# Packed tables for the first layer's routed rows, group 0's results weighed on chip, and slot biases added per tile

## The chip, the cores and the metric

One NeuronCore of a Trainium2 chip runs the whole program in one launch. The metric is device time in microseconds (us), the median of several executions. TensorE is PE, VectorE is DVE, ScalarE is ACT, GpSimd is POOL, and SyncE is SP, which only issues DMAs here.

## The reference

`x` is 4 x 1024 rows of 256 floats. Four steps, each added to `x`: a memory built from the normalized rows and a context, a feed-forward layer with eight routed experts and one shared one, an attention over 64 context rows, and a second expert layer. The change touches the second step, called the first layer below:

```python
shared = silu(X @ sW1 + sb1) @ sW2 + sb2
logits = einsum('btd,ed->bte', X, routing_W) + expert_bias
activation = sqrt(softplus(logits))
top_vals, top_idx = top_k(activation, 2)
combine = sum(one_hot(top_idx, 8) * top_vals[..., None], axis=-2)
hdn = silu(einsum('nd,edh->enh', Xf, rW1) + rb1[:, None, :])
y = einsum('enh,ehd->end', hdn, rW2) + rb2[:, None, :]
routed = einsum('ne,end->nd', cf, y)
return shared + routed          # added to x
```

## The kernel before

The 4096 rows lie in SBUF as 32 tiles of 128 rows in `X`, their normalized form in `N0`. The first layer works in two groups of 16 tiles, each of four quads (four tiles). A group goes through these stages.

- `scores`: PE transposes a quad's normalized rows (L753), ACT and DVE copy the halves to SBUF (L1155, L1576), PE forms the eight scores of each row, ACT takes them out, and PE turns them (L761).
- `choose`: DVE takes the two best experts of each row (L1633 to L1638), PE counts ranks by two matmuls (`ranks`), and `places` on DVE makes from these the slot of each row: 40 slots of 128 rows a group, every slot with one expert. An expert's rows fill whole slots, so up to 127 rows of its last slot are empty. DVE then forms the weights (L1649 to L1653), and counts `rout` up for POOL.
- `send_rows`: POOL scatters the rows into a DRAM table by indirect DMA (L528), first choice and second choice, 16 tiles each, the weight as column 256 of 260. Since a row of `N0` has one weight column, the second choice waits half by half until the first has left, copies its weights in (L542), drains and goes on. SP has filled the table with zeros before (L347 for group 0, 5.2 MB; L360 for group 1, eight pieces of 650 KB).
- `routed`: 40 slots. SP loads a slot's 128 rows into one of eight `fx` buffers (L385), six slots ahead. PE transposes (L836), DVE copies the expert's first weights `fw` by a register (L1673) and the rows `fxT` (L1675), PE multiplies (up), ACT makes silu `fh` (L1201), PE multiplies (down) and adds the expert's bias by a one-row matmul of `b2p` with ones, ACT scales by the weight column to `fy` (L1207), and SP stores `fy` to a results table (L393).
- `shared`: for each quad PE up, ACT silu, PE down with a one-row bias matmul for each tile, ACT eviction `ysh` (L1186); DVE adds it to `X` (L1661).
- `collect`: POOL reads each row's two results back from DRAM by indirect DMAs that add into `X` (L553), one for each tile and choice. Those of group 0 stand between the two routed stages and run during `routed(1)`; those of group 1 come after it, into the attention.

Every engine has its own stream of instructions in the order in which the code is written, and semaphores join them. PE's order is `scores(0)`, the rest of the context's keys and values, `ranks(0)`, the folded weights for the attention (`fold`), `shared(0)`, `scores(1)`, `ranks(1)`, `routed(0)`, `shared(1)`, `routed(1)`. DVE's is the memory's norm and sum for the first half of the rows (L1553, L1569), `scores(0)`, `choose(0)`, the same for the second half, `choose(1)`, and then the slots with the shared sums between them. POOL's is `send_rows(0)`, `send_rows(1)`, `collect` of group 0. The biases `b2p` are kept as two rows (high and low part, L1230 on ACT and L1543 on DVE), made before `scores(0)`. The helper that issues matmuls has L657 for all of them.

Of the kernel before, what the change touches and what calls it, by code (L numbers as in the profile page):

```python
# [36 lines left out]
P = 128  # L37
# [42 lines left out]
XB, YB = 8, 4  # L80
# [8 lines left out]
def build(nc, x, ctx_in, conv_w, conv_b, rout_w, rout_b, sw1, sb1, sw2, sb2, rw1, rb1, rw2, rb2,  # L89
          wq, bq, wk, bk, wv, bv, wo, bo, wr, w1, w2, w3, out):  # L90
    st = ExitStack()
    with st:
# [15 lines left out]
        ones_r = ones[:, :].bitcast(F32R)  # L108
# [21 lines left out]
        hot = hot2[:, 0, :]  # L130
        sp_x, sp_e, sp_r = (sb(n, [P, 2, LT]) for n in ("sp_x", "sp_e", "sp_r"))
# [10 lines left out]
        eid = sb("eid", [P, LA], I32)  # L142
        e_f, left, first_open = (sb(n, [P, E]) for n in ("e_f", "left", "first_open"))
# [7 lines left out]
        minus = sb("minus", [P, 1])  # L151

# [19 lines left out]
        N0 = sb("N0", [P, TILES, XW], stack=s1)  # L172
# [14 lines left out]
        hsh = [cu[:, k, :, :].rearrange("p a n -> p (a n)") for k in range(2)]  # L187
        xT4 = sb("xT4", [P, LQ, DC, QN], stack=s1)
        b2_raw = [[convw_sb[r:r + 1, :, :, :].rearrange("p k c n -> p (k c) n"), CT[r:r + 1, 0:1, :]] for r in (0, 32)]
        sw1_sb = sb("sw1_sb", [P, DC, H0], stack=s1)  # L190
        sw2_sb = sb("sw2_sb", [P, D], stack=s1)
        b2p = sb("b2p", [P, E9, D], F32R, s1)
# [11 lines left out]
        sb("under_w", [P, 4096 - XB * XW - 2 * DC * P - 2 * W1 - 2 * P - YB * D - 2 * QT * D + 2048 + 1952], stack=s2)  # L204
# [10 lines left out]
        def pieces(v, k):  # L215
# [38 lines left out]

        XS = nc.dram_tensor("xs_dram", [LA * P, XW], F32).ap()
# [7 lines left out]
        names = """consts ctx_in u_in x_in0 x_in1 x_in2 x_in3 s_in0 s_in1 s_in2 s_in3 wq_in kvo_in w_in0 w_in1 w_in2 w_in3 w_hi w_lo cols_in rest_in cw_in l1_in zeroed0 zeroed1  # L263
            u_norm q_cs
            pre_t pre_ts wqt_p wqt_sb k_p k_sb v_p v_sb a_p vw_p st_sb st_out00 st_out01 st_out02 st_out10 st_out11 st_out12 st_out20 st_out21 st_out22 st_out30 st_out31 st_out32
            b2_in b2_hi b2_lo b2_zero sw_in rw_in
            l_sa l_sb l_sc2 l_nr l_tp l_xa l_xd l_lg l_lt l_tn l_ev l_su l_hs l_sy l_xu
            f_tp f_xt f_h f_hs f_y f_ys
            l_ga l_gb
# [38 lines left out]
        def _(sp):  # L308
# [7 lines left out]
            def memory_rows(b):  # L316

                t0, k = b * BT, S // RATE
                sp.dma_start(N0[:, t0:t0 + 4, 0:D],
                             x[b, k:k + CONV, :].rearrange("(t p) d -> p t d", p=P)).then_inc(s[f"s_in{b}"], 16)  # L320
                sp.dma_start(N0[:, t0 + 4:t0 + 7, 0:D],
                             x[b, CONV + S:T - S, :].rearrange("(t p) d -> p t d", p=P)).then_inc(s[f"s_in{b}"], 16)
                sp.dma_start(N0[0:S, t0 + 7, 0:D], x[b, T - S:T, :]).then_inc(s[f"s_in{b}"], 16)
                sp.dma_start(N0[S:P, t0 + 7, 0:D], ctx_in[b]).then_inc(s[f"s_in{b}"], 16)

# [9 lines left out]
            zeros = zero4[:, :].rearrange("p (a d) -> p a d", a=1)  # L335
            rows_of = [XS[LS * P * g:LS * P * (g + 1), :].rearrange("(p r) d -> p r d", p=P) for g in range(LG)]
            k = LS // PAIRS
# [4 lines left out]
            for routed_, shared_ in b2_raw:  # L342
                sp.dma_start(routed_, rb2.rearrange("(a e) n -> a e n", a=1)).then_inc(s["b2_in"], 16)
                sp.dma_start(shared_, sb2.rearrange("(a e n) -> a e n", a=1, e=1)).then_inc(s["b2_in"], 16)
            for b in (2, 3):
                x_rows(b)
            sp.dma_start(rows_of[0], zeros.to_broadcast([P, LS, XW])).then_inc(s["zeroed0"], 16)  # L347
            sp.dma_start(sw1_sb[:, :, :], sw1.rearrange("(c p) h -> p c h", p=P)).then_inc(s["sw_in"], 16)
            sp.dma_start(sw2_sb[:, :], sw2).then_inc(s["sw_in"], 16)
            for j in range(PAIRS):  # L350
# [9 lines left out]
                sp.dma_start(rows_of[1][:, k * j:k * j + k, :], zeros.to_broadcast([P, k, XW])).then_inc(s["zeroed1"], 16)  # L360
# [51 lines left out]
            for b in range(1, NB):  # L412
# [8 lines left out]
                if b == 1:  # L421
                    sp.wait_ge(s["consts"], 4)
# [26 lines left out]
            for i in (0, 2):  # L449
                sp.wait_ge(s["m_add"], QUADS - 3 + i // 2)  # L450
                for k in range(2):
                    sp.dma_start(late_ym(i, k), late_rows(i, k)).then_inc(s[f"z_in{i}"], 16)
# [7 lines left out]
        def _(po):  # L460
# [27 lines left out]
            po.memset(b2p[:, :, :].bitcast(F32), 0.0)  # L488
            po.drain()
            po.sem_inc(s["b2_zero"], 1)  # L490
# [8 lines left out]
            po.memset(N0[:, :, D:XW], 0.0)  # L499
# [18 lines left out]
            po.sem_inc(s["consts"], 1)  # L518

# [5 lines left out]
            def send(k, t0, t1, done):  # L525

                for t in range(t0, t1):
                    po.indirect_dma_start(  # L528
                        XS, bass.IndirectOffsetOnAxis(ap=slot[k][:, t:t + 1], axis=0),
                        N0[:, t, :], None).then_inc(s[done], 16)  # L530

            def send_rows(g):

                po.wait_ge(s[f"zeroed{g}"], 16 * (1, PAIRS)[g])
                po.wait_ge(s["rout"], g + 1)
                half = LT // 2
                parts = [(LT * g, "l_sa"), (LT * g + half, "l_sb")]
                for t, done in parts:
                    send(0, t, t + half, done)
                for t, done in parts:  # L540
                    po.wait_ge(s[done], 16 * half * (g + 1))
# [882 lines left out]
        def _(ve):  # L1424
# [165 lines left out]
            def places(n, cols, prefix, totals, tot_, inc_, cm, heads, base, nslots, at, t0, done):  # L1590
# [32 lines left out]
                if done:  # L1623
                    ve.sem_inc(s[done], 1)
# [547 lines left out]
```

## Time and profile before

| what | value |
|---|---|
| median of 3 runs | 900.37 us (893.63 to 902.42) |
| profiled execution: time, span | 900.61 us, 898.8 us |
| mean granted TensorE clock in it | 0.951 |
| busy share of PE, DVE, ACT, POOL | 87%, 60%, 53%, 46% |

The span runs from the first to the last instruction in the trace. Busy shares are means over stages that differ: the first layer ends at about 297 us, attention follows, and the second expert layer takes the rest. Only the first is changed. In the rows a time is counted from the span's start, and "[2.95 <-ACT xT L1155]" means that the engine stood idle for 2.95 us and that ACT's write of `xT` ended it; "issue" means that nothing the trace shows was waited for.

### The profile page before, as it was taken

Reading aid. Unit: us, or ns where it says so; the run is one execution under the profiler, and the core shown is the slowest. Engines: PE = TensorE matmul, PEld = TensorE weight load, DVE = VectorE, ACT = ScalarE, POOL = GpSimd, SP = SyncE. Lnnn points to the kernel's source line nnn. Section 1 sums busy time; section 2 is a strip of 40 time slices with the busy share of each in tenths; the row PEclk is TensorE's granted clock in tenths of the full one; section 3 lists DMA queues with packets and bytes.
Section 4 is the critical chain, followed back from the end, with each engine's and each line's share of the span. In section 5 each row is a group of like instructions: output and inputs, shape, how many; then the busy total and the mean of one; then the engine's idle time right before and its main releaser. Section 6 shows DMA issues by size and latency. Waiting matters only on the chain.

```text
span 898.8 us, 16504 instructions
## 1 busy us (share of the span) xinstructions
PE 784.7 (87%) x4534; PEld 680.0 (76%) x4534; DVE 540.7 (60%) x1428; ACT 472.6 (53%) x1321; POOL 417.0 (46%) x380
## 2 busy tenths in 40 slices
PE   3889983999889599999999897798999999999991
PEld 1636642886778388898989787687988999999991
DVE  5847827552455379889998988547333334355452
ACT  1458642554455477777877687542323333334330
POOL 2201645653764098888554368503773222222221
PEclk9899996999999789999999999599999999999997
DMA  8899983886798763373440412642442222365524
GB/s 260 284 292 339 322 288 122 258 261 178 156 219 198 256 139 83 62 176 82 129 116 1 141 49 73 213 132 72 137 132 87 72 66 67 96 188 181 183 95 158
DMA packets 122114, 143.01 MB, mean 159 GB/s; under 512 B 10391, under 2 KB 113612, under 8 KB 121004
## 3 DMA queue, kind: packets, MB, share of 16 engines
q1 hardware_dynamic: 90520, 92.03, 34.9%
q0 software_dynamic: 19856, 38.88, 15.9%
q10 hardware_dynamic: 11654, 11.05, 3.8%
q8 instruction: 44, 0.72, 0.4%
q14 instruction: 40, 0.33, 0.1%
HBM read 71.28 MB, written 70.65 MB: 158 GB/s over the span
## 4 chain that ended last, share of the span: by engine, by line
PE 47%; DVE 16%; POOL 8%; issue 8%; ACT 8%; DVEq 7%; DMA 5%; SPq 1%; POOLq 0%; ACTq 0%
PE psum L657 27%; POOL xs_dram L602 6%; ACT pr L1290 5%; PE psum L1010 4%; PE psum L1015 4%; PE psum L1011 4%; DVE nmx L1965 3%; DVE sm L1970 2%; PE psum L1024 2%; DVEq L1971 2%; DMA fx<-xs_dram 2%; PE psum L836 2%; PE psum L996 1%; DVEq L1734 1%; DMA X<-in_x_dram 1%
## 5 line engine op out<-in xcount | busy, mean ns | idle before, releaser
L615 POOL DMA_INDIRECT yk_dram<-ys,L x71 | 69.2, 974 | 194.8 <-ACT ys L1374 187.7
L1290 ACT ACTIVATE pr<-psum,nmx 128x64 f32<-128x64 f32 x512 | 108.5, 362 | 45.1 <-DVE nmx L1965 45.1
L2085 DVE TENSOR_TENSOR hs<-psum,hs 128x384 f32<-128x384 f32 x71 | 39.7, 560 | 148.3 <-PE psum L1015 122.5
L553 POOL DMA_INDIRECT X<-yl_dram,slots_y x64 | 101.3, 1583 | 38.0 <-issue 15.1
L1010 PE MATMUL psum<-whi,xTh 128*128 x284 | 109.9, 387 | 2.7 <-ACT xTh L1362 2.7
L657 PE MATMUL psum<-w_sb,cz 128*128 x426 | 105.2, 384 | 5.2 <-ACT ys L1374 5.2
L528 POOL DMA_INDIRECT xs_dram<-N,slots x64 | 64.3, 1005 | 97.2 <-DVEq L1654 56.9
L1011 PE MATMUL psum<-wlo,xTh 128*128 x284 | 96.4, 339 | 0.0
L595 POOL TENSOR_TENSOR pr<-pr,sm 128x1024 f32<-128x1024 f32 x32 | 62.4, 1950 | 71.3 <-DVE sm L1972 70.9
L657 PEld LDWEIGHTS psum<-w_sb,cz 128*128 128x128 f32 x426 | 76.0, 192 | 13.9 <-issue 6.3
L602 POOL DMA_INDIRECT xs_dram<-N,slots x64 | 68.4, 1069 | 18.8 <-issue 18.8
L1015 PE MATMUL psum<-whi,xTl 128*128 x284 | 73.9, 341 | 3.6 <-DVE xTl L2103 3.6
L1374 ACT ACTIVATE ys<-psum,wcol 128x256 f32<-128x256 f32 x71 | 33.7, 475 | 65.5 <-PE psum L657 54.1
L1361 ACT ACTIVATE wcol<-xs 128x1 f32<-128x1 f32 x71 | 20.9, 295 | 78.1 <-PE psum L996 78.1
L657 PE MATMUL psum<-rw_sb,fh 128*128 x160 | 54.7, 424 | 8.4 <-issue 4.2
L1368 ACT ACTIVATE hs<-psum 128x384 f32<-128x384 f32 x71 | 34.9, 492 | 48.4 <-PE psum L1015 43.5
L1010 PEld LDWEIGHTS psum<-whi,xTh 128*128 128x128 f32 x284 | 54.2, 191 | 6.0 <-issue 4.3
L1207 ACT ACTIVATE fy<-psum,fx 128x256 f32<-128x256 f32 x80 | 38.0, 475 | 35.5 <-PE psum L657 35.5
L1011 PEld LDWEIGHTS psum<-wlo,xTh 128*128 128x128 f32 x284 | 54.3, 191 | 1.8
L1015 PEld LDWEIGHTS psum<-whi,xTl 128*128 128x128 f32 x284 | 51.6, 190 | 5.3 <-DVE xTl L2103 5.2
L657 PE MATMUL psum<-fxT,fw 128*128 128x128 f32 x320 | 50.9, 283 | 4.4 <-DVE fxT L1675 4.3
L657 PE MATMUL psum<-b2p,ones 128*128 (+1 forms) x112 | 53.1, 474 | 0.0
(328 smaller groups left out, 1891.3 us busy)
## 6 DMA issues: line engine op xcount, KB each, us to landing
fx<-xs_dram SPq DMA_DIRECT2D x80, 130.0 KB, 3.4
xs_dram<-fill SPq DMA_DIRECT2D x4, 2600.0 KB, 17.7
yl_dram<-fy SPq DMA_DIRECT2D x80, 128.0 KB
xs<-xs_dram SPq DMA_DIRECT2D x71, 130.0 KB, 2.1
wlo<-in_L_ffn_W_dram SPq DMA_DIRECT2D x4, 1536.0 KB, 9.6
ym<-yk_dram ACTq DMA_DIRECT2D x12, 512.0 KB, 5.1
xs_dram<-cz SPq DMA_DIRECT2D x1, 5200.0 KB, 28.5
xs_dram<-cz SPq DMA_DIRECT2D x8, 650.0 KB, 7.0
```

Source lines behind the costliest of these rows:

```text
L528: po.indirect_dma_start(XS, bass.IndirectOffsetOnAxis(ap=slot[k][:, t:t + 1], axis=0), N0[:, t, :], None).then_inc(s[done], 16)
L553: po.indirect_dma_start(X[:, t, :], None, YL[b // 2], bass.IndirectOffsetOnAxis(ap=slot_y[k][:, t:t + 1], axis=0), compute_op=ALU.add).the ...
L595: po.tensor_tensor(v, v, sm[n % 2][:, :].rearrange("p (a b) -> p a b", b=1).to_broadcast([P, NHEAD, S]), ALU.mult).then_inc(s["a_pn"], 1)
L602: po.indirect_dma_start(XS1, bass.IndirectOffsetOnAxis(ap=slot[k][:, t:t + 1], axis=0), Nw[:, t, part], None).then_inc(s[f"sc{k + 1}"], 16)
L615: po.indirect_dma_start(YK, bass.IndirectOffsetOnAxis(ap=yid[:, j:j + 1], axis=0), ys[j % YB], None).then_inc(s[f"y_out{j % YB}"], 16)
L657: return nc.tensor.matmul(o, l, r, start=start, stop=stop)
L1010: nc.tensor.matmul(o, xTh[b][:, c, :], wh[c], start=c == 0, stop=False)
L1011: nc.tensor.matmul(o, xTh[b][:, c, :], wl[c], start=False, stop=False)
L1015: last = nc.tensor.matmul(o, xTl[b][:, c, :], wh[c], start=False, stop=c == DC - 1)
L1207: act(fy[j % YB], bank[(7, 5)[j % 2]][:, 0:D], ACT.Copy, scale=fx[j % XB][:, D:D + 1]).then_inc(s["f_ys"], 1)
L1290: last = act(pr[b][:, S * h:S * h + S], bank[2 * b + h // 8][:, S * (h % 8):S * (h % 8) + S], ACT.Exp, bias=nmx[:, h:h + 1])
L2085: tt(hs[j % 2], bank[4 + j % 2][:, 0:H1], hs[j % 2], ALU.mult).then_inc(s["e_hg"], 1)
```

## The change

1. **Packed tables.** Each group has a table of its own, 4096 rows and a tail of 128 zero rows; the fills at L347 and L360 are gone. Rows of an expert follow those of the one before without a gap. DVE works out for each slot the row `wst[j]` at which it begins, and SP reads that number from SBUF into a register before each load. What stands in a slot behind an expert's last row are rows of the next expert, whose results nobody fetches. Results keep their 128-row slots.
2. **Group 0 is weighed after its results.** Its rows are 256 wide and carry no weight, so its 32 scatters follow one another. ACT evicts `fy` without weights for it. POOL fetches results into six buffers `gy` (`fetch`), DVE adds `weight * gy` to `X` (`gathered`): for pieces 0 to 4 ahead of `routed(1)`, for pieces 5 to 15 in slots 5 to 15 of it, for the even ones of 16 to 31 in slots 16 to 30. The odd ones are weighed and added by POOL itself (`weigh`). Group 1 keeps weights in its rows and its adding DMAs.
3. **Biases per tile.** The one-row bias matmuls go. DVE builds a matrix of weights by row and expert (`combined`), PE transposes it, and one matmul a tile in `shared_down` adds weights times biases to the shared result (the sum of `sb2` is in it).
4. **Order.** `choose` ends with the slots and counts `rout` up there; `counts`, `windows`, `results`, `row_scale` and `combined` are what is left of it. For group 0 they follow at once, for group 1 they stand in slots 4, 7, 10, 13 and 16 of `routed(0)`. POOL's scatters of group 1 wait for `l_ws`, which `row_scale(1)` counts up in slot 13. PE's `shared(0)` is split: four `shared_up` before `scores(1)`, four `shared_down` behind it.

The core of the diff:

```diff
+XC = [nc.dram_tensor(f"xc_dram{g}", [ROWS_L + P, (D, XW)[g]], F32).ap() for g in range(LG)]
...
-            sp.dma_start(rows_of[0], zeros.to_broadcast([P, LS, XW])).then_inc(s["zeroed0"], 16)
...
-                sp.dma_start(rows_of[1][:, k * j:k * j + k, :], zeros.to_broadcast([P, k, XW])).then_inc(s["zeroed1"], 16)
...
             def routed_rows(g):
-                for done in ("l_sa", "l_sb"):
-                    sp.wait_ge(s[done], 8 * LT * (g + 1))
-                sp.wait_ge(s["l_sc2"], 16 * LT * (g + 1))
+                sp.wait_ge(s["l_ws"], g + 1)
+                if g:
+                    sp.wait_ge(s["l_s1"], 16 * LT)
...
                 def load(j):
+                    row = sp.value_load(wst[0:1, j:j + 1], min_val=0, max_val=ROWS_L)
                     if j >= XB:
                         sp.wait_ge(s["f_ys"], j - XB + 1)
-                    sp.dma_start(fx[j % XB], XS[j * P:j * P + P, :]).then_inc(s[f"xs_in{j % XB}"], 16)
+                    sp.dma_start(fx[j % XB][:, 0:(D, XW)[g]], XC[g][bass.ds(row, P), :]).then_inc(s[f"xs_in{j % XB}"], 16)
...
+            def fetch(i):
+                k, t = place(i)
+                po.indirect_dma_start(
+                    gy[i % GB], None, YL[0], bass.IndirectOffsetOnAxis(ap=slot_y[k][:, t:t + 1], axis=0)).then_inc(s[f"l_g{i % GB}"], 16)
+            def weigh(i):
+                k, t = place(i)
+                po.wait_ge(s[f"l_g{i % GB}"], 16 * (i // GB + 1))
+                po.tensor_scalar(gy[i % GB], gy[i % GB], wl[:, k, t:t + 1], None, ALU.mult)
+                po.drain()
+                po.tensor_tensor(X[:, t, :], X[:, t, :], gy[i % GB], ALU.add).then_inc(s["l_pa"], 1)
+                po.drain()
...
-            for b in range(2):
-                for k in range(2):
-                    collect(b, k, b * BT, b * BT + BT)
+            for i in range(4 * BT + 2):
+                if i > 2 * BT + 2 and i % 2:
+                    weigh(i - 2)
+                if i < 4 * BT:
+                    if i >= GB and (i < 2 * BT + GB or i % 2 == 0):
+                        po.wait_ge(s["l_ad"], added(i - GB))
+                    fetch(i)
...
+            def gathered(i):
+                k, t = place(i)
+                ve.wait_ge(s[f"l_g{i % GB}"], 16 * (i // GB + 1))
+                stt(X[:, t, :], gy[i % GB], wl[:, k, t:t + 1], X[:, t, :], ALU.mult, ALU.add).then_inc(s["l_ad"], 1)
...
             choose(0)
+            bias_low()
+            counts(0)
+            windows(0)
+            results(0)
+            row_scale(0)
+            combined(0)
             memory_norm(1)
...
+                    if j == 4:
+                        counts(1)
+                    if j == 7:
+                        windows(1)
+                    if j == 10:
+                        results(1)
+                    if j == 13:
+                        row_scale(1)
+                    if j == 16:
+                        combined(1)
...
+                    if g and 5 <= i < 16:
+                        gathered(i)
+                    if g and 16 <= i < 32 and i % 2 == 0:
+                        gathered(i)
```

On PE, around the ranks of group 1, the program before goes from the turned scores (L761) to the ranks (L657 with `M`) and straight to the transposes of the first routed slot (L836):

```order
L761 MATMUL psum<-ident,convw_sb 128x8 x3
L657 MATMUL psum<-M,upper 128x128 [waits r_m]
L657 MATMUL psum<-M,ones_b 128x128
L836 MATMUL psum<-ident,fx 128x128 [waits xs_in0,l_ev,rw_in]
L836 MATMUL psum<-ident,fx 128x128
```

Now (the helper's line is L720, `cT` the transposed matrix of weights, `b2w` the biases, and `cu` and `U` hold silu's results) the same place reads:

```order
L720 MATMUL psum<-sw_sb,cu 128x256
L720 MATMUL psum<-b2w,cT 128x256
L720 MATMUL psum<-M,upper 128x128 [waits r_m]
L720 MATMUL psum<-M,ones_b 128x128
L720 MATMUL psum<-sw_sb,U 128x256 [waits l_ev,l_hs,c_sb]
L720 MATMUL psum<-b2w,cT 128x256
```

So the shared results of group 0 came in between: two quads ahead of the ranks, two behind them and ahead of the first slot.

On SP, in the middle of `routed(0)`, a store and a load took turns:

```order
L393 DMA yl_dram<-fy 128x256 [waits f_ys]
L385 DMA fx<-xs_dram 128x260
L393 DMA yl_dram<-fy 128x256 [waits f_ys]
L385 DMA fx<-xs_dram 128x260 [waits f_ys]
L393 DMA yl_dram<-fy 128x256 [waits f_ys]
```

Now each load has the read of its row number (`wst`) ahead of it, with three register instructions:

```order
L423 DMA yl_dram<-fy 128x256 [waits f_ys]
L412 TENSOR_LOAD wst
L412 ISA x2
L415 ISA [waits f_ys]
L415 DMA fx<-xc_dram 128x256
L423 DMA yl_dram<-fy 128x256 [waits f_ys]
```

The read stands behind the store of a slot, which waits for ACT's eviction, so that a round of SP holds a store, a read and a load in a row.

On POOL, behind `routed(0)`, the results of group 0 were 32 adding DMAs, here as far as the second choice of the second batch:

```order
L553 DMA X<-yl_dram,slots_y 128x256 [waits ys_out2,ys_out1,ys_out3,ys_out0,l_xu]
L553 DMA X<-yl_dram,slots_y 128x256 x7
L553 DMA X<-yl_dram,slots_y 128x256 [waits l_ga]
L553 DMA X<-yl_dram,slots_y 128x256 x15
L553 DMA X<-yl_dram,slots_y 128x256 [waits l_gb,l_ga]
```

Now they are fetches into `gy` (`l_ad` counts what DVE has added, `l_g0` to `l_g5` what has landed), and from the 18th on POOL's own products and sums stand between them:

```order
L593 DMA gy<-yl_dram,slots_y 128x256 [waits ys_out2,ys_out1,ys_out3,ys_out0,l_xu]
L593 DMA gy<-yl_dram,slots_y 128x256 x5
L593 DMA gy<-yl_dram,slots_y 128x256 [waits l_ad] x13
L600 TENSOR_SCALAR gy<-gy,wl 128x256 [waits l_g5]
L602 TENSOR_TENSOR X<-X,gy 128x256
L593 DMA gy<-yl_dram,slots_y 128x256 [waits l_ad] x2
L600 TENSOR_SCALAR gy<-gy,wl 128x256 [waits l_g1]
L602 TENSOR_TENSOR X<-X,gy 128x256
```

So POOL waits for DVE's sums, and DVE, which carries the slots of `routed(1)`, waits for POOL's fetches.

## Rows read from the trace of the kernel before

**Rows 1.** The page's first line.
```profile
span 898.8 us, 16504 instructions
```
**Rows 2.** ACT's timeline in the slots: start us, us, instruction, count, [idle before <-releaser].
```profile
152.48 0.37 ACT L1201 ACTIVATE fh<-psum,fw 128x128 f32<-128x128 f32 x1 [9.19 <-PE psum L657]
...
209.09 0.37 ACT L1201 ACTIVATE fh<-psum,fw 128x128 f32<-128x128 f32 x1
...
283.93 0.37 ACT L1201 ACTIVATE fh<-psum,fw 128x128 f32<-128x128 f32 x1 [0.19 <-PE psum L657]
...
285.15 0.37 ACT L1201 ACTIVATE fh<-psum,fw 128x128 f32<-128x128 f32 x1 [0.19 <-PE psum L657]
```
**Rows 3.** DVE's timeline: first and last rows' copy of group 1's slots.
```profile
228.13 0.42 DVE L1675 COPY fxT<-psum 128x256 f32<-128x256 f32 x1 [5.28 <-PE psum L836]
...
291.15 0.42 DVE L1675 COPY fxT<-psum 128x256 f32<-128x256 f32 x1
```
**Rows 4.** Windows: from:to, us, then PE, PEld, DVE, ACT, POOL busy, PEclk, DMA share, GB/s.
```profile
150.00:211.00 61.00, 57.05 (x357) 50.34 (x358) 32.33 (x84) 33.40 (x80) 32.29 (x34) 0.96 0.73 225
```
**Rows 5.** PE's timeline in the scores of group 0.
```profile
57.86 1.88 PE L657 MATMUL psum<-xT,cols 128*8 128x512 f32 x4 [2.95 <-ACT xT L1155]
...
62.85 1.09 PE L753 MATMUL psum<-ident,N 128*128 128x128 f32 x8
```
**Rows 6.** DVE's timeline from group 0's rows to group 1's choice.
```profile
59.19 1.37 DVE L1569 TENSOR_SCALAR N<-X,mean,rstd 128x256 f32<-128x256 f32 x4
...
74.43 2.28 DVE L1543 TENSOR_TENSOR b2p<-convw_sb,b2p 1x2048 fp32r<-1x2048 f32 x1
...
85.93 0.19 DVE L1460 TENSOR_TENSOR ta<-xstats 128x16 f32<-128x16 f32 x1 [0.17 <-issue]
...
108.05 2.67 DVE L1569 TENSOR_SCALAR N<-X,mean,rstd 128x256 f32<-128x256 f32 x8
...
134.51 0.29 DVE L1633 TENSOR_TENSOR L<-psum,rb_bc 128x128 f32<-128x128 f32 x1 [4.36 <-PE psum L761]
```
**Rows 7.** ACT's timeline: a shared quad's eviction, and the first copy of group 1's scores.
```profile
120.20 1.09 ACT L1186 ACTIVATE ysh<-psum 128x512 f32<-128x512 f32 x2 [2.61 <-PE psum L657]
122.70 1.07 ACT L1155 ACTIVATE xT<-psum 128x512 f32<-128x512 f32 x2
```
**Rows 8.** POOL's timeline: group 1's scatters, with the weight copy between two halves.
```profile
149.79 0.95 POOL L528 DMA_INDIRECT xs_dram<-N,slots  x1 [7.67 <-DVEq L1654]
...
185.96 0.21 POOL L542 COPY N<-m 128x8 f32<-128x8 f32 x1
189.85 0.98 POOL L528 DMA_INDIRECT xs_dram<-N,slots  x1 [3.67 <-issue]
...
198.75 0.96 POOL L528 DMA_INDIRECT xs_dram<-N,slots  x1 [0.30 <-issue]
```
**Rows 9.** DMA issues in the window 212 to 232 us: count, KB each, median us to landing.
```profile
fx<-xs_dram SPq DMA_DIRECT2D x7, 130.0 KB, 4.9
X<-yl_dram,slots_y POOLq DMA_INDIRECT x8, 3.8
```
**Rows 10.** Groups by line and form, POOL: busy us, mean ns | idle before, releaser.
```profile
L610 POOL TENSOR_SCALAR N<-X,rstd,nshift 128x256 f32<-128x256 f32 x16 | 9.1, 572 | 0.0
```
**Rows 11.** SP's timeline: one round of store and load.
```profile
177.16 0.32 SPq L393 DMA_DIRECT2D yl_dram<-fy  x1
177.53 0.46 SPq L385 DMA_DIRECT2D fx<-xs_dram  x1
```
**Rows 12.** PE's timeline: a slot's up product, and the down product behind a register read.
```profile
248.68 0.61 PE L657 MATMUL psum<-fxT,fw 128*128 128x128 f32 x4
249.71 0.69 PE L657 MATMUL psum<-rw_sb,fh 128*128 x2 [0.42 <-ACT fh L1201]
```
**Rows 13.** DVE's timeline: an instruction, and the weight copy behind a register read.
```profile
287.67 0.68 DVE L1686 TENSOR_TENSOR Vl<-vraw,Vh 128x512 fp32r<-128x512 f32 x1
288.26 0.29 DVE L1673 COPY fw<-rw_sb 128x257 f32 x1
```

More of the change, by code:

```diff
@@ L79 @@
 DEEP = 3
[L80 removed]
+XB, YB, GB = 8, 4, 6
+ROWS_L = 2 * LT * P
+FETCHED = 4 * BT // GB + 1
 AHEAD = 6
@@ L518, in _ @@
             po.sem_inc(s["consts"], 1)
+            po.wait_ge(s["pre_t"], 4)
+            po.memset(b2_raw, 0.0)
+            po.drain()
+            po.sem_inc(s["consts"], 1)
             def after(n):
@@ L532, in send_rows @@
             def send_rows(g):
-                po.wait_ge(s[f"zeroed{g}"], 16 * (1, PAIRS)[g])
                 po.wait_ge(s["rout"], g + 1)
                 half = LT // 2
[L537 to L541, printed above, removed]
-                    po.tensor_copy(N0[:, t:t + half, D:D + 1], m2[:, t:t + half].rearrange("p (t a) -> p t a", a=1))
-                    po.drain()
-                    send(1, t, t + half, "l_sc2")
+                if g == 0:
+                    for k in range(2):
+                        send(0, k, 0, LT, "l_s0")
+                else:
+                    po.wait_ge(s["l_ws"], LG)
+                    parts = [(LT, "l_sa"), (LT + half, "l_sb")]
+                    for t, done in parts:
+                        send(1, 0, t, t + half, done)
+                    for t, done in parts:
+                        po.wait_ge(s[done], 16 * half)
+                        po.tensor_copy(N0w[:, t:t + half, D:D + 1], wl[:, 1, t:t + half].rearrange("p (t a) -> p t a", a=1))
+                        po.drain()
+                        send(1, 1, t, t + half, "l_s1")
@@ L803, in shared_up, with combine @@
                 last.then_inc(s["l_su"], 1)
+            def combine(g):
+                pe.wait_ge(s["c_in"], g + 1)
+                if g:
+                    pe.wait_ge(s["f_ys"], LS - 1)
+                else:
+                    pe.wait_ge(s["b2_lo"], 1)
+                for q in range(LQ):
+                    last = nc.tensor.transpose(bank[7][:, P * q:P * q + P], cmb[:, q, :], ident[:, :])
+                last.then_inc(s["c_tp"], 1)
             def shared_down(q):
+                pe.wait_ge(s["c_sb"], q // LQ + 1)
                 pe.wait_ge(s["l_hs"], q + 1)
@@ L880, in _ @@
                 fold(j)
-            shared(0)
+            combine(0)
+            for q in range(LQ):
+                shared_up(q)
             scores(1)
-            ranks(1)
+            for q in range(LQ):
+                shared_down(q)
+                if q == 1:
+                    ranks(1)
             routed(0)
@@ L1239, in _ @@
             table(1, ACT.Silu)
-            shared(0)
+            combine(0)
+            for q in range(LQ):
+                silu(q)
             table(2, ACT.Ln)
             scores(1)
-            softplus(1)
+            for q in range(LQ):
+                shared_out(q)
+                if q == 1:
+                    softplus(1)
             table(1, ACT.Silu)
@@ L1764, in _ @@
             shared_add(LQ)
+            gathered(0)
+            gathered(1)
             shared_add(LQ + 1)
+            for i in range(2, 5):
+                gathered(i)
             routed(1)
```

332 lines of the change are left out of this document (203 added, 129 removed).

## Prediction

> **What bounds the kernel now.** I read first the page's head and its chain that ended last, to see which of the stages carry the end [rows 1]. The span is 898.8 us and the run 900.61, so 1.8 us lie around the span. The median of the runs shown, 900.37, agrees with the profiled run. The sum below is made against 900.61. After that I went through the timelines by engine, stage by stage.
>
> In the slots the reader should look at ACT's silu of one slot and of the next. In `routed(0)` the first and last of 40 stand at 152.48 and 209.09 us, so a slot takes 56.61 / 39 = 1.45 us. At its best ACT does one in 1.22 us (283.93 to 285.15), and its 0.19 us of idling is ended by PE [rows 2]. PE, its clock at 0.96, is busy 57.05 of 61 us in this stretch, DVE only 32.33 [rows 4]. So DVE has room in a slot, PE and ACT have little. `routed(1)` runs from the first copy of rows at 228.13 to the last at 291.15: 63.0 us, 1.62 a slot [rows 3]. Everything behind it (attention, second layer) keeps its code, and I let it shift as a whole with that last copy.
>
> **The change part by part,** along the path to that copy.
>
> *1. Start.* ACT's copies of the biases (L1230) stand ahead of the first scores, and PE waits 2.95 us for ACT's `xT` at 57.86. With them gone the next bound is DVE's rows, which end at 59.19 + 1.37 = 60.56, where PE transposes them at 62.85 [rows 5, 6]. Gain 2.3 us: `choose(0)` and what DVE does behind it start 2.3 earlier.
>
> *2. DVE between the halves.* Before, from the bias at 74.43 to the second half's norm at 85.93, 11.5 us [rows 6]. Now DVE starts at 72.1 and has the ranks' part, counts, windows, results, row scale and combined, some 46 small instructions, and a bias block. Price of one: `choose(1)` runs from 134.51 [rows 6] to the first scatter at 149.79 [rows 8] in 15.3 us with about 50 of them, 0.3 us each. 46 x 0.3 = 13.8, 1 more for the wide ones (320 columns), 2.3 for the bias block as for the old one at 74.43: 17.1. It ends at 89.2, 3.3 us later than before. The first quad of the second half, half of the 2.67 us at 108.05, is then ready at 108.05 + 1.35 + 3.3 = 112.7. PE's four `shared_up`, which moved ahead of it, end earlier and cost nothing; if DVE were earlier by 3.3 they would be next.
>
> *3. Scores(1).* ACT's first copy of scores came at 122.70, since PE did `shared(0)` first, and DVE's choice began 11.8 us later, at 134.51 [rows 6, 7]. Now the copy can come at 112.7 + 1.1 of transposes (the 1.09 at 62.85 [rows 5]) = 113.8. With 1.0 for PE's transposes of `combined(0)` in between, the choice begins at 126.6, 7.9 us earlier.
>
> *4. Up to the slots.* The four `shared_down` now lie here. ACT's eviction of one took 2.61 of waiting and 1.09 [rows 7], so 4 x 3.7 = 14.8, and 0.7 for softplus. They cover the choice. First transposes at 142.1, first silu 1.6 later at 143.7, against 152.48 [rows 2]: 8.8 us gained. Group 0's scatters, now with no halves to wait for, are long done.
>
> *5. Routed(0).* The slot without its bias matmul: I take 1.40, just under the 1.45, since ACT reaches 1.22 with the bias matmul in place [rows 2]; the ends are 1.22 and 1.45. DVE's five blocks of group 1 are 12.7 us by the price above. Each stops DVE for longer than it is ahead (two `fxT` buffers), so they are not hidden, except for what DVE idles in a slot (1.40 less its two copies and waits, some 0.5 us) and in the neighbours: I take 7 of the 12.7, the ends being 2 and 12.7. 39 x 1.40 + 7 = 61.6. Last silu 205.3, against 209.09: the gain shrinks to 3.8.
>
> *6. Group 1's rows.* The scatters now wait for `row_scale(1)` in slot 13: 143.7 + 13 x 1.40 + 3.9 (blocks before it, net) + 2.9 = 168. They took from 149.79 to 198.75 + 0.96, 49.9 us [rows 8], and keep their halves: 218, where it was 199.7. The 18.3 us that POOL is late meet a slack that was there. SP then loads: 3.6 landing of the last scatter (near the 3.8 of POOL's adding DMAs), 1.8 for `vraw` and the first row number, 4.9 for landing [rows 9], 0.7 for transposes: rows copied at about 228. DVE also has `gathered` 0 to 4 ahead of it. A fetch costs what a scatter does, 0.96 and 0.30 between [rows 8]; the fifth starts at 223, lands at 226.8, its sum takes as long as the 0.42 of a copy [rows 3], and the first slot's copies 0.9: 228.1. Before: 228.13 [rows 3]. So all that was gained up to here is spent: 0.
>
> *7. Routed(1).* Slots 0 to 12 go at 1.40, 16.8 us, and about 1.2 pass until the fetch of piece 18 goes out. From there POOL works in pairs: `weigh`, fetch, fetch. `weigh(i)` waits for the landing of a piece fetched one issue earlier, multiplies (L610's like, 0.57 us [rows 10]), drains, adds (0.6), drains. That the drain also waits for DMAs of POOL's own is read from the weight copy: it began as an issue of 0.96 ended, took 0.21, and the next scatter began at 189.85, after 3.67 us that nothing visible ended; about 4.9 from the start of the last issue, against 1.3 from scatter to scatter [rows 8]. A pair: 1.27 to the second fetch's start, 3.6 to landing, 0.3, then 0.6 and 0.3: 6.1 us. DVE needs one even piece in two slots, so it waits at 6.1 where it could go at 2.8, and the slots with it. Six pairs, 36.6; 3.6 for the last landing; nine more slots at 1.28 and 0.4: 16.8 + 1.2 + 36.6 + 3.6 + 11.9 = 70.1, against 63.0. Loss 7.1 us. The pair's ends: 4.3, if a fetch lands in 2.5 and the drain waits for no DMA (2.5 + 0.57 + 0.6 + two gaps of 0.30); 7.1, if the drain takes the full 4.9 (1.27 + 4.9 + 0.6 + 0.3). I take 6.1, next to the row.
>
> *Nothing:* the fills (10.4 MB) ran beside folds that wait for PE and ACT; what DMA they free no engine waited for. If the scatters of group 0 had been late because of them, it would count in step 4, where `shared_down` now ends last. Group 1's collecting DMAs remain.
>
> *SP's reads.* Each load has a read of a row number ahead of it. A round of SP was a store 0.32 and a load 0.46, 0.05 between [rows 11]; a read is not shown on SP. On DVE the weight copy behind a register read begins 0.59 after the instruction before it, which lasts 0.68, so there the read shows no cost [rows 13]; on PE the down product begins 1.03 after the up product, 0.42 of it idle and put down to `fh` [rows 12]. Ends 0 and 1.03; I take 0.59, the row that shows a read hidden beside other work. Round 1.4, as long as a slot: nothing lost. The Trainium skill, "DMA: Bandwidth & Descriptors", section "Latency and other measured facts", gives a floor of about 600 ns for one `tensor_load`; by the skill's figure a round would be an estimated 1.4 too, and rival B the less likely one. DVE's 0.59 agrees with it, no row of SP shows it.
>
> The sum: 900.61 + 0 + 7.1 = 907.7. I give 907.
>
> **The rivals.**
>
> A. *POOL keeps pace* (ends on the other side). For it: plain fetches don't read `X`, DMA is freer without the adding transfers, and between scatters POOL's gap is only 0.30 [rows 8]. Against it: the 3.67 behind the copy. If a pair takes 2.8, two slots of DVE's own pace, `routed(1)` runs at 40 x 1.40 = 56 us, 7 less than the 63.0: 893.6. With blocks of DVE hidden better (2 of 12.7, `row_scale(1)` 3 us sooner) step 6 gains 2 more, where PE's `shared(1)` is next: 891.5. It decides from a pair below 4.9: at 4.9 step 7 comes to 63 and the change to nothing; below it the kernel is faster.
>
> B. *SP's read of the table binds.* With 1.03 for a read the round is 1.8 a slot. Loads start six slots ahead, so `routed(0)` loses some 34 x 0.4 less the lead, and the first copy of group 1 comes at 232.6; `routed(1)`, its 40 slots and four of lead, takes 44 x 1.8 = 79.2, 16.2 more: 900.6 + 4.5 + 16.2 = 921. For it: store, read and load are in one stream; against it: the DVE row.
>
> C. *DVE's blocks cost in full*: 12.7 in `routed(0)`. `row_scale(1)` ends at 171 to 173, the scatters 3.4 later, and with them the first copy at 231.5: 907.7 + 3.4 = 911. For it: PE and ACT have only two buffers' lead; against it: DVE is busy about half of the stretch [rows 4].
>
> **How the numbers follow.** Forecast 907 with pairs of 5.2 to 7.1 (902 to 914): chance 0.46. A 0.30, B 0.12, C 0.12. A measurement of this kernel can tell about 1% from no change, so faster is below 891.4 and slower above 909.4. The forecast's 0.46: 0.32 within, 0.14 slower. A: 0.18 faster, as its lower time of 891.5 still leaves the early stages' price at its bounds (slots at 1.22), 0.12 within. B: slower. C: 0.09 slower, 0.03 within. Faster 0.18, same 0.47, slower 0.35. The range 888 to 919 takes in A with some 3 us from the faster slots, and leaves out most of B and what lies beyond A's bounds.
>
> **What would show it.** Right: first silu of group 0 near 143.7; 61 to 62 us to its last; group 1's first scatter at about 168 and last at 218; first copy of group 1 near 228; in `routed(1)` DVE idling at `gathered` for DMAs to `gy`, POOL's pairs 6.1 us apart with some 3.5 idle behind L600, slots in pairs of 6 us in the second half; last copy near 298. A shows as pairs under 4.9, B as PE's transposes waiting for DMA of `fx` with SP's issues 1.8 apart, C as silus that stop for 2 to 3 us in slots 4, 7, 10, 13 and 16. The prediction is wrong if the last copy of group 1 falls outside 279 to 309, or if the stages behind it take longer or shorter than before by more than 2 us.

## The result and the profile after

The changed kernel took 919.57 us (median of 10 runs, 913.78 to 922.25), the kernel before 895.94 (10 runs, 890.05 to 902.42): ratio 1.026, 95% interval 1.022 to 1.030, about 23 us slower. The forecast was 907, in a range of 888 to 919. The profiled execution after took 918.79 with a span of 917.0, against 898.8 [rows 1]. The profiled execution before lies 4.7 us above that kernel's median, so the two spans differ by 18.2 us only, and the rows below account for those. Where the time went, by ACT's silus, DVE's copies of rows and the spans:

| point on the path | before | forecast | after |
|---|---|---|---|
| first silu of group 0 | 152.48 | 143.7 | 147.12 |
| last silu of group 0 | 209.09 | 205.3 | 216.98 |
| first copy of rows, group 1 | 228.13 | 228.1 | 236.60 |
| last copy of rows, group 1 | 291.15 | 298.2 | 312.24 |
| span | 898.8 | 906 | 917.0 |

ACT's timeline after, the silus that answer to [rows 2], with the 19th in between (start us, us, instruction, idle before):

```profile
147.12 0.37 ACT L1291 ACTIVATE fh<-psum,fw 128x128 f32<-128x128 f32 x1 [0.26 <-PE psum L720]
...
182.98 0.37 ACT L1291 ACTIVATE fh<-psum,fw 128x128 f32<-128x128 f32 x1 [0.28 <-PE psum L720]
...
216.98 0.37 ACT L1291 ACTIVATE fh<-psum,fw 128x128 f32<-128x128 f32 x1
...
237.83 0.37 ACT L1291 ACTIVATE fh<-psum,fw 128x128 f32<-128x128 f32 x1 [0.36 <-PE psum L720]
...
313.63 0.37 ACT L1291 ACTIVATE fh<-psum,fw 128x128 f32<-128x128 f32 x1
```

`routed(0)`, from its first silu to its last, took 69.9 us instead of 56.6 and ate all that the start had gained, and more. Its first 18 slots, with DVE's blocks in them, took 35.9 us (1.99 each), its last 21, which hold none, still 34.0 (1.62 each; before, the same 21 took 30.5). In the window of [rows 4] PE is now busy 46.4 of 61 us, where it was 57.1, at much the same granted clock (0.95, was 0.96):

```profile
150.00:211.00 61.00, 46.41 (x260) 36.24 (x259) 35.26 (x107) 24.39 (x66) 24.94 (x26) 0.95 0.60 187
```

So two things slow it, and the second has nothing to do with the blocks. It is seen on SP. Its timeline in those last slots:

```profile
194.48 0.34 SPq L415 DMA_DIRECT2D fx<-xc_dram  x1
194.87 0.44 SPq L423 DMA_DIRECT2D yl_dram<-fy  x1
196.05 0.34 SPq L415 DMA_DIRECT2D fx<-xc_dram  x1
196.43 0.45 SPq L423 DMA_DIRECT2D yl_dram<-fy  x1
197.63 0.34 SPq L415 DMA_DIRECT2D fx<-xc_dram  x1
```

A round here is 1.57 us. Of the 19 rounds between 178 and 212 us 12 take 1.55 to 1.60, the others up to 2.47 for a reason that wasn't found. In 18 of 20 the store follows the load within 0.05 us, so SP hardly ever waits for a result: it is the pace, as e3 will show. Before, the store was followed by the load 0.05 us later [rows 11]. Now 0.75 us lie between the store's end and the load's start: the read of `wst` and what belongs to it.

The stall of `routed(1)` is on POOL. Its timeline from the first product on:

```profile
252.62 0.94 POOL L593 DMA_INDIRECT gy<-yl_dram,slots_y  x1 [0.69 <-DVE X L1801]
254.34 1.15 POOL L593 DMA_INDIRECT gy<-yl_dram,slots_y  x1 [0.77 <-DVE X L1801]
258.92 0.93 POOL L600 TENSOR_SCALAR gy<-gy,wl 128x256 f32<-128x256 f32 x1 [3.43 <-DMA gy<-yl_dram,slots_y]
262.20 1.28 POOL L602 TENSOR_TENSOR X<-X,gy 128x256 f32<-128x256 f32 x1 [2.36 <-issue]
264.27 1.02 POOL L593 DMA_INDIRECT gy<-yl_dram,slots_y  x1 [0.79 <-issue]
265.60 0.96 POOL L593 DMA_INDIRECT gy<-yl_dram,slots_y  x1 [0.31 <-issue]
...
290.27 1.02 POOL L593 DMA_INDIRECT gy<-yl_dram,slots_y  x1 [0.79 <-issue]
291.59 0.96 POOL L593 DMA_INDIRECT gy<-yl_dram,slots_y  x1 [0.31 <-issue]
293.19 0.92 POOL L600 TENSOR_SCALAR gy<-gy,wl 128x256 f32<-128x256 f32 x1 [0.64 <-DMA gy<-yl_dram,slots_y]
294.71 0.87 POOL L602 TENSOR_TENSOR X<-X,gy 128x256 f32<-128x256 f32 x1 [0.59 <-issue]
296.37 1.01 POOL L593 DMA_INDIRECT gy<-yl_dram,slots_y  x1 [0.79 <-issue]
```

The chain of one pair can be read off: a piece lands 2.9 us after its fetch began (290.27 to 293.19), product 0.92, the drain until 294.71, sum 0.87, a drain of 0.79: 6.10 us. DVE stands still for it. Its waits from 264 to 303 us (waited for: us in total, times, longest):

```profile
DVE X L1801 <- DMA gy<-yl_dram,slots_y: 20.4, 6, 4.1
DVE fw L1819 <- ACT fh L1291: 1.1, 2, 0.7
```

20.4 us of 39 are idle, and since DVE carries `fw` and `fxT`, PE and ACT are held with it.

### The profile page after: what moved, and what is told of

Same layout as the page of the kernel before. It is cut to its first block, busy times and chain, and to the rows that moved or that the text cites. A ratio compares the mean times of both kernels' runs of the same rounds, so it can differ in the third digit from the quotient of the medians.

```text
span 917.0 us, 16800 instructions
## 1 busy us (share of the span) xinstructions
PE 791.5 (86%) x4462; PEld 673.4 (73%) x4462; DVE 560.7 (61%) x1481; ACT 466.3 (51%) x1319; POOL 411.9 (45%) x399
## 4 chain that ended last, share of the span: by engine, by line
PE 37%; DVE 21%; issue 11%; POOL 10%; DVEq 7%; ACT 7%; DMA 4%; SPq 2%; POOLq 1%; ACTq 0%
PE psum L720 18%; POOL xs_dram L665 6%; ACT pr L1379 5%; PE psum L1089 4%; PE psum L1094 4%; PE psum L1090 4%; DVE nmx L2138 3%; DVE sm L2143 2%; PE psum L1103 2%; DVEq L2144 2%; DMA fx<-xc_dram 2%; PE psum L1075 1%; DVEq L1897 1%; DVE xstats L1570 1%; POOL gy L593 1%
## 5 line engine op out<-in xcount | busy, mean ns | idle before, releaser
L568 POOL DMA_INDIRECT xc_dram<-N,slots x64 | 65.2, 1019 | 119.0 <-DVEq L1794 52.5
L720 PE MATMUL psum<-w_sb,cz 128*128 x426 | 105.0, 383 | 5.0 <-ACT ys L1463 5.0
L720 PEld LDWEIGHTS psum<-w_sb,cz 128*128 128x128 f32 x426 | 75.8, 191 | 13.6 <-issue 6.1
L665 POOL DMA_INDIRECT xs_dram<-N,slots x64 | 68.4, 1068 | 18.8 <-issue 18.8
L720 PE MATMUL psum<-fxT,fw 128*128 128x128 f32 x320 | 55.5, 300 | 21.3 <-DVE fxT L1821 21.2
L720 PEld LDWEIGHTS psum<-fxT,fw 128*128 128x128 f32 x320 | 46.5, 209 | 25.9 <-DVE fxT L1821 25.4
L720 PE MATMUL psum<-rw_sb,fh 128*128 x160 | 57.8, 445 | 7.5 <-issue 4.7
L1291 ACT ACTIVATE fh<-psum,fw 128x128 f32<-128x128 f32 x80 | 29.4, 367 | 52.8 <-PE psum L720 52.5
L612 POOL DMA_INDIRECT X<-yl_dram,slots_y x32 | 50.3, 1573 | 7.5 <-issue 6.1
```

Of the source, the lines that this page charges most:

```text
L568: po.indirect_dma_start(XC[g], bass.IndirectOffsetOnAxis(ap=slot[k][:, t:t + 1], axis=0), N0w[:, t, 0:(D, XW)[g]], None).then_inc(s[done], 16)
L612: po.indirect_dma_start(X[:, t, :], None, YL[1], bass.IndirectOffsetOnAxis(ap=slot_y[k][:, t:t + 1], axis=0), compute_op=ALU.add).then_inc ...
L665: po.indirect_dma_start(XS1, bass.IndirectOffsetOnAxis(ap=slot[k][:, t:t + 1], axis=0), Nw[:, t, part], None).then_inc(s[f"sc{k + 1}"], 16)
L720: return nc.tensor.matmul(o, l, r, start=start, stop=stop)
```

## The experiments

Nine kernels, all edits of the changed one: e1 to e3 each take away one suspected cost, e4 joins them, e5, e7 and e9 go on from there, and e6 and e8 measure the two disputed waits, SP's read and POOL's drain, by themselves.

**e1: POOL weighs nothing.**

```diff
-                if i > 2 * BT + 2 and i % 2:
-                    weigh(i - 2)
...
-                    if i >= GB and (i < 2 * BT + GB or i % 2 == 0):
+                    if i >= GB:
...
-                    if g and 16 <= i < 32 and i % 2 == 0:
+                    if g and 16 <= i < 32:
                         gathered(i)
```

> POOL weighs nothing: DVE adds all 32 pieces of group 0, one in each slot from the sixth on. Theory (POOL's chain of fetch, landing, product, drain, sum, drain sets the second half of routed(1), 6.35 us for two slots): the stretch from the 18th fetch to the last silu of group 1, 59 us, falls to about 47, since a slot then costs 1.57; total 919.6 - 11.5 = 908. Rival (a fetch's landing amid the slots' own traffic is the limit, whoever weighs): DVE then waits at every slot instead of at every second one, total within 3 us of 919.6.

Measured 904.4 us, 1.009 of before (1.005 to 1.012), so 15 less than the changed kernel. `routed(1)` from first to last silu fell from 75.8 to 60.3, below the 63.3 of before; `routed(0)` was 70.8, 0.9 longer. The stretch from the fetch of piece 18 to the last silu fell from 59.3 to 43.3. The theory holds, with a larger price than it had named: from 238 to 300 us DVE doesn't wait once for a fetch, so six buffers hide a landing amid the slots' traffic. This edit takes product, drains and the handing over between two engines away at once; what the drain alone does is for e8.

**e2: row scale ahead of the slots.**

```diff
             choose(1)
+            counts(1)
+            row_scale(1)
             routed(0)
...
-                    if j == 4:
-                        counts(1)
-                    if j == 7:
+                    if j == 4:
                         windows(1)
-                    if j == 10:
+                    if j == 8:
                         results(1)
-                    if j == 13:
-                        row_scale(1)
-                    if j == 16:
+                    if j == 12:
                         combined(1)
```

> counts(1) and row_scale(1) run ahead of routed(0), where DVE idles 6.2 us for PE's first transposes; windows, results and combined stay in slots 4, 8, 12. Theory (a block inside the slots is paid nearly in full, and the slots' end sets the shared stage and group 1): routed(0) 69.9 us falls by the 5.7 that slots 5 and 14 lose now, group 1's scatters begin 28 us earlier and are no longer near the bound; total 914. Rival (the blocks only move the delay to the start of routed(0), or the scatters' earlier traffic slows the slots): total within 2 us of 919.6.

Measured 913.39, the theory's time, but not by its path alone. The first 18 slots fell from 35.9 to 30.6, by 5.3, with blocks of 5.6 us gone: a block in the slots is paid nearly in full, as the theory said. The last 21 took 35.2: they gave 1.2 back, still at SP's pace. Ahead of the slots the blocks weren't free either. The first silu did not move (146.97), but group 1's choice had begun 1.8 us earlier than in the changed kernel (128.63 against 130.39), for a reason told under step 1 below. From that choice to the first silu it is 16.7 us in the five runs with nothing in front and 18.4 in the five with these two blocks: they cost 1.6 there. Of the 6.2 us between the spans 1.8 are thus the earlier start, and another 1.8 lie behind the last slot. So 2.6 are the edit's, where the theory wanted 5.7, and that the total fits is partly luck.

**e3: four row numbers by one read.** `value_load` of one number becomes one read of four into four registers; the bounds checks stay.

> SP reads four row numbers with one read instead of one each. Theory (a round of SP, store, read, load, is 1.57 us and sets the pace of slots that nothing else holds): SP's round falls to about 1.0, free slots go back to 1.45; routed(0) loses about 3.5 us in its 22 last slots, the first half of routed(1) 1.5; total 915. Rival (SP's round only follows the slots): total within 1.5 us of 919.6, slots at 1.57 as before.

Measured 918.21: the pace came as the theory said, the time didn't. The last 21 slots fell from 34.0 to 30.3 and the last silu of group 0 to 213.56, 3.4 earlier. But group 1 began at 237.59 as before. DVE's timeline shows why:

```profile
231.45 1.22 DVE L1814 TENSOR_TENSOR X<-X,wq_sb 128x1024 f32<-128x1024 f32 x1
232.58 0.93 DVE L1808 SCALAR_TENSOR_TENSOR X<-gy,wl,X 128x256 f32<-128x256 f32 x2
234.90 0.48 DVE L1808 SCALAR_TENSOR_TENSOR X<-gy,wl,X 128x256 f32<-128x256 f32 x1 [1.39 <-DMA gy<-yl_dram,slots_y]
235.66 0.29 DVE L1826 COPY fw<-rw_sb 128x257 f32 x1 [0.28 <-issue]
```

DVE waits for fetches that POOL could only issue from 224.59 on, behind the scatters of group 1, whose start hangs on `row_scale(1)` in slot 13. So SP's round and POOL's late scatters lay side by side: taking one away shows the other. The total, 1.4 us less, lies within the spread of the runs.

**e4: all three.**

> The three edits together. Theory: the three sums add, 919.6 - 11.5 - 5.7 - 5 = 897 to 898, near the kernel before. Rival (they share one cover, SP's round or POOL's queue, so that one hides the other): 903 to 908.

Measured 894.1, 0.998 of before (0.995 to 1.001), 25 less than the changed kernel. Here the gain of e3 counts, since e2 has started the scatters earlier. ACT's timeline of e4, at the same silus:

```profile
148.43 0.37 ACT L1296 ACTIVATE fh<-psum,fw 128x128 f32<-128x128 f32 x1 [1.90 <-PE psum L725]
...
178.61 0.37 ACT L1296 ACTIVATE fh<-psum,fw 128x128 f32<-128x128 f32 x1 [0.30 <-PE psum L725]
...
208.44 0.37 ACT L1296 ACTIVATE fh<-psum,fw 128x128 f32<-128x128 f32 x1
...
285.79 0.37 ACT L1296 ACTIVATE fh<-psum,fw 128x128 f32<-128x128 f32 x1
```

`routed(0)` is at 60.0 us, its last 21 slots at 1.42 each. So the three edits together give back the whole loss of 23 us. Of the 27.0 us between the two spans 19.0 are in `routed(1)`, and 8.2 between group 1's choice and the last silu of group 0.

**e5: windows and results in the gap between the routed stages** (on top of e4; SP waits for them by a semaphore).

```diff
             routed(0)
+            windows(1)
+            results(1)
             shared_add(LQ)
```

> As e4, and windows(1) and results(1) leave the slots for the gap between routed(0) and routed(1), where DVE idles some 10 us for the shared results (SP waits for them ahead of group 1's loads). Theory (a block in the slots is paid nearly in full): routed(0) falls from 60.0 by 3 to 4, everything behind it shifts: 894.1 - 3.5 = 890.5. Rival (SP's round, 1.44 a slot in e4, already holds the slots, so the blocks' cost is covered): within 1 us of 894.1.

Measured 891.24, 0.992 of before (0.988 to 0.995). Both sides are in the profile: the first 18 slots fell from 30.2 to 26.8, as the theory wanted, and the last 21 rose from 29.8 to 32.6, as the rival had it, to 1.55 a slot. `routed(0)` as a whole gained 0.7. In the gap the blocks, 4.1 us long, cost nothing: from the last silu of group 0 to the first of group 1 it is 20.6 us in e4 and in e5. The two profiled executions have the same span (890.0), so no trace shows where the 2.9 us between the medians come from, and that stays open.

**e6: the read without its bounds checks** (the changed kernel, two register instructions less a read).

> The changed kernel with SP's row number read without its two bounds checks (two register instructions less a read; nothing else). Theory (the 0.75 us from store to load is the read's own latency): SP's round stays near 1.5, total within 1.5 us of 919.6. Rival (the checks cost most of it): SP's round falls below 1.2, free slots of routed(0) to 1.45, its last 21 slots from 34.0 to 30.5; total all the same at 918 to 919, since POOL's scatters of group 1 end last there, as with e3.

Measured 917.48. SP's timeline:

```profile
188.13 0.33 SPq L422 DMA_DIRECT2D fx<-xc_dram  x1
188.52 0.43 SPq L430 DMA_DIRECT2D yl_dram<-fy  x1
189.43 0.33 SPq L422 DMA_DIRECT2D fx<-xc_dram  x1
```

The round is 1.30, between the two theories: of the 0.75 us from store to load 0.48 are the read, 0.27 the checks. The last 21 slots took 32.0 where they had taken 34.0 (a round of 1.30 would make 27.3; some rounds are much longer, the longest with a store of 2.60 us), and the first silu of group 1 stayed where it was, at 238.33. The total, 2.1 us less, lies within the spread of the runs, as with e3.

**e7: e5 with single unchecked reads.**

> As e5, with single reads without bounds checks in place of reads of four. Theory (SP's read latency holds the slots): between e5 and 3 us more than it. Rival (checks cost most of the read): 1 to 2 us less than e5, 889.

Measured 888.07 against 897.39 of before in the same runs: 0.991 (0.988 to 0.994). That is 3.2 less than e5, the rival's direction, though the runs of the two overlap. This version is faster than both the kernel before, by 0.9%, and the changed one. From first to last silu its `routed(0)` takes 58.1, its `routed(1)` 55.1, where before had 56.6 and 63.3. Most of its gain is in `routed(1)`. There, plain fetches and DVE's sums stand in place of POOL's adding DMAs, and the bias matmuls are gone; which of the two it is wasn't told apart. **e9**, the same with `combined(1)` in the gap and two numbers a read, did no more:

> As e7, with combined(1) in the gap between the routed stages too, ahead of windows(1), and two unchecked row numbers a read. Theory (blocks in slots are paid, those in the gap are free as long as PE does not wait for them): routed(0) loses another 1 us, but PE needs combined(1) first in the gap, where its transposes then wait about 1.8 us; total within 1.5 us of e7's 888. Rival (SP's round still holds e7's slots): reads of two take 0.2 off a round, total 885.

Measured 887.92, 0.992 (0.989 to 0.995). The total is the theory's, e7's time, and the rival's 885 didn't come. But the theory's two terms aren't in the trace: `routed(0)` took 60.5 us, 2.5 more than in e7 and not 1 less, and the gap from the last silu of group 0 to the first of group 1 is 20.65 in both, with no wait added. e9 came out even since its slots began 1.9 us earlier (146.87 against 148.77), by the clock told under step 1, and since the stages behind them took 2.5 less. Why its slots took longer stays open.

**e8: weigh later.** The changed kernel with `weigh(i - 4)` where it had `weigh(i - 2)`, to tell a drain's wait from the wait for the piece.

> The changed kernel with weigh two pieces later: POOL weighs piece i-4 where it weighed i-2, so the piece has landed long before and only the drains are left to wait, with two fetches just issued. Theory (a drain waits until POOL's own fetches have landed): a pair stays at 5.7 to 6.4 us, for the drain behind the product waits for the second fetch, total within 3 us of 919.6. Rival (the pair's length came from waiting for the landing of the piece weighed, and a drain costs 0.3): a pair takes 2 x 1.27 + 0.92 + 0.87 + 0.9 = 5.2 or less, seven pairs save 7, total 912.

Measured 915.27, 4 below the changed kernel and 1.3 below what the theory had allowed. POOL's timeline, one pair and the last two weighs:

```profile
291.15 1.02 POOL L593 DMA_INDIRECT gy<-yl_dram,slots_y  x1 [0.79 <-issue]
292.48 0.95 POOL L593 DMA_INDIRECT gy<-yl_dram,slots_y  x1 [0.30 <-issue]
293.48 0.94 POOL L600 TENSOR_SCALAR gy<-gy,wl 128x256 f32<-128x256 f32 x1
295.48 0.88 POOL L602 TENSOR_TENSOR X<-X,gy 128x256 f32<-128x256 f32 x1 [1.06 <-issue]
297.14 1.03 POOL L593 DMA_INDIRECT gy<-yl_dram,slots_y  x1 [0.78 <-issue]
...
301.35 0.92 POOL L600 TENSOR_SCALAR gy<-gy,wl 128x256 f32<-128x256 f32 x1 [0.50 <-issue]
302.43 0.72 POOL L602 TENSOR_TENSOR X<-X,gy 128x256 f32<-128x256 f32 x1 [0.16 <-issue]
```

The product no longer waits for a DMA, but the drain behind it grew to 1.06, and the sum starts 3.0 us after the second fetch began. The pair stays at 5.99; the four before it took 6.0 to 7.7. Behind the last product, with no fetch on its way, the drain takes 0.16. DVE shows what the drain waits for, since DVE waits for the same second fetch. Here is its sum in the changed kernel, for the pair at 290.27:

```profile
294.52 0.48 DVE L1801 SCALAR_TENSOR_TENSOR X<-gy,wl,X 128x256 f32<-128x256 f32 x1 [3.92 <-DMA gy<-yl_dram,slots_y]
```

POOL's sum followed at 294.71. In all eleven pairs of the two kernels in which DVE stood waiting for the second fetch, POOL's sum starts 0.19 to 0.20 us after DVE's. So the drain does wait for the landing of POOL's own last fetch, and weighing later doesn't shorten a pair. What e8 gained lies ahead of the pairs: the first weighing stands one pair later, and from the fetch of piece 18 to that of piece 30 it is 39.8 us instead of 43.3.

## Why the prediction was wrong

The sign was right (7 us more), the size was not. The last copy came at 312.24, behind the 309 that the prediction had set as its bound. Of its 14.0 us beyond the forecast, 8.5 were there at the first copy of group 1, and 5.5 came behind it. The forecast of 907 stood on a time of before that was 4.7 us above the median of ten runs, which by luck brought it nearer to the 919.57: the change itself was priced at 7.1 and measured at 23.6. Steps 5 and 7 hold most of the miss.

- **Step 1 held only where the clock did.** The choice of group 0 began 0.9 us later (69.97 against 69.04), not 2.3 earlier. ACT's bias copies were gone, but PE's folds ahead of them ended later: ACT evicted the last at 55.29, before at 52.12. The window of 28 to 46 us shows where: PE works as much, at a lower granted clock. Before (columns as in [rows 4]), and the first four matmuls of the context's keys in it:

```profile
28.00:46.00 18.00, 16.02 (x69) 12.03 (x70) 14.04 (x51) 8.40 (x20) 3.58 (x16) 0.81 0.92 309
37.59 1.10 PE L657 MATMUL psum<-ctxT,wk_sb 128*128 128x256 f32 x4 [1.66 <-POOLq L517]
```

  The same after:

```profile
28.00:46.00 18.00, 16.48 (x70) 13.74 (x70) 15.39 (x52) 8.29 (x19) 6.02 (x19) 0.62 0.86 301
38.49 2.04 PE L720 MATMUL psum<-ctxT,wk_sb 128*128 128x256 f32 x4 [1.45 <-POOLq L553]
```

  A granted clock of 0.62 is more of the lower of its two levels (1.2 and 2.4 GHz). It isn't the change that decides it: over 28 to 70 us e2 and e9 had 0.92, as the kernel before had, the changed kernel and the others 0.84 to 0.88. At 0.92 the four matmuls took 1.10 again, and the choice began at 67.31 (e2) and 67.03 (e9), 1.7 and 2.0 us earlier than before. So step 1's gain is there, nearly as large as forecast, and in the profiled execution the clock cost it. What makes the clock differ between runs stays open. DVE's first instruction of the choice, in the changed kernel and in e2:

```profile
69.97 0.29 DVE L1709 TENSOR_TENSOR L<-psum,rb_bc 128x128 f32<-128x128 f32 x1 [1.75 <-PE psum L824]
...
67.31 0.29 DVE L1709 TENSOR_TENSOR L<-psum,rb_bc 128x128 f32<-128x128 f32 x1 [1.75 <-PE psum L824]
```

- **Step 2 was right in its sum** (17.1): from the ranks' copy at 75.43 to the second half's norm at 91.91 it took 16.5. It carried step 1's miss on.
- **Steps 3 and 4 were right in their lengths.** From the second half's norm to its choice (130.39) it took 38.5 us, where 37.4 was forecast, and from there to the first silu 16.7, where 17.1 was. With step 1's miss the first silu came at 147.12, 3.4 late.
- **Step 5 is the one that failed**: 69.9 us instead of 61.6. It took a DVE block for half hidden and SP's round for no longer than a slot, and both were wrong. "7 of the 12.7" for the blocks was too little: 35.9 less 18 x 1.40 is 10.7, and ACT's silus stop for 2.3 to 5.3 us behind the slots with blocks, near the sign of rival C; e2's first slots got 5.3 back by losing 5.6 us of blocks. That is 3.7 of the 8.3 us. The other 4.6 are in the last 21 slots, 1.62 each instead of 1.40, held by SP's round, and e3 gives 3.7 of them back. That is rival C and a part of rival B at once; they had been priced one by one.
- **Step 6 had the wrong path in front.** (Its own terms add up to 168.7 for the scatters' start and, by SP, to 229.0 for the rows' copy, where 168 and 228 were written; that is small beside the miss.) The scatters began 5.7 later, as POOL's timeline shows, the first and the last (after, answering to [rows 8]):

```profile
173.69 0.95 POOL L568 DMA_INDIRECT xc_dram<-N,slots  x1 [52.52 <-DVEq L1794]
...
223.13 0.96 POOL L568 DMA_INDIRECT xc_dram<-N,slots  x1 [0.30 <-issue]
```

  From the first to the end of the last it took 50.4 us, near the forecast's 49.9. The forecast had POOL's queue come last; what came last at the first copy was PE, whose `shared(1)` could only start when `routed(0)` ended. PE's timeline at the end of that stage and at the first transposes of group 1, and DVE's first copy:

```profile
235.64 0.59 PE L720 MATMUL psum<-sw_sb,cu 128*128 128x256 f32 x2
235.88 0.47 PE L720 MATMUL psum<-b2w,cT 128*128 128x256 f32 x1
236.19 0.60 PE L911 MATMUL psum<-ident,fx 128*128 128x128 f32 x4
...
236.60 0.42 DVE L1821 COPY fxT<-psum 128x256 f32<-128x256 f32 x1 [2.29 <-PE psum L911]
```

  DVE had been ready since 234.3, its `fw` copied, and idled 2.29 for PE. The three arrivals, POOL's, DVE's and PE's, lie within a few us of each other, as forecast, which is why e3 alone gained nothing.
- **Step 7 had the right mechanism and a size too small**: 75.6 instead of 70.1. The fetch of piece 18 went out 17.7 us after the first copy (18.0 forecast). From there to that of piece 30, 43.3 instead of 36.6: five of the six pairs took 5.9 to 7.2, near the 6.1, but the first took 11.3, since its piece landed 6.3 us after its fetch (252.62 to 258.92) and the drain ended 2.36 after the product; why that piece landed so late isn't shown. That the others fit 6.1 is partly luck: from the second fetch to POOL's sum it was 3.1 us where the forecast had 3.9, and the sum with the drain behind it took 1.66 where it had 0.9. Nor did the sign "some 3.5 idle behind L600" come: it was 0.43 to 1.45 behind the first pair, since L600 itself waits for its piece to land. The end was as forecast (2.8 to landing, then 11.7 for nine slots).
- **SP's reads** were priced at 0.59, the round at 1.4. The read itself is 0.48 (e6), its checks, which the prediction left out, 0.27, and the round 1.57. The Trainium skill, "DMA: Bandwidth & Descriptors", "Latency and other measured facts", gives a floor of about 600 ns for such a read; the rows here come out below it without checks and above it with them, and the rows decide.
- **The stages behind** shifted as a whole but for 2.9 us, more than the 2 us that the prediction had allowed: from the last copy to the span's end 604.8, before 607.7. The nine experiments, with nearly the same code there, have 603.0 to 606.1, so most of this is a difference between runs.
- **Rival A** failed: no pair went below the 4.9 us that it needed, the shortest took 5.9, and e8 shows why, since the drain waits for a fetch. e4 reached its upper time of 894, but with the weighing taken from POOL and the other two edits beside it; the weighing alone (e1) left 904.

## What to carry to other kernels

Before a chain of small work is moved into a loop, ask what each engine has left in one turn, the DMA queue's engine too: a register read with its checks in SP's stream made SP the slowest engine of a loop in which it had never shown. In this loop, whose engines run two buffers apart, added work was paid nearly in full (5.3 of 5.6 us, e2); where its engine waits for another it was free (e5) or cost 1.6 of 5.6 (e2), so look for the gaps first. When several paths arrive within a few us of each other, one repair alone may show nothing (e3, e6), and only the mix tells what each is worth. And before a small gain is put down to an edit, compare where the runs began: here the clock ahead of the first layer moved the first choice by up to 3 us between runs of the same code.

## What the runs showed of the hardware

- A drain on POOL behind a product lasted 0.16 to 0.23 us with no DMA of POOL's on its way, and until the landing of the last fetch otherwise (0.43 to 2.72 us idle ahead of the sum; the sum starts 0.19 to 0.20 after DVE takes up the same landing).
- POOL's product of 128x256 took 0.92 us here, where L610's like took 0.57 [rows 10]. DVE stood idle beside the one at 293.19, so it isn't DVE's work that slows it; what does wasn't tried.
- One read of four numbers with checks held SP, from the store's end to the load, for 1.54 us in three of the five cases in e3's last slots and for 2.12 and 2.26 in two; a read of one number took 0.75. The three loads behind a read of four still began 0.17 to 0.20 us after their stores, so at 1.54 a load costs 0.53 on average, a third less.
